# Expert stage of a graph and expert kernel: another branch on the number of tiles, gate share multiplied out of PSUM, empty slots without scatters

## The diff under test

`branch` gets a number of steps in place of `narrow` and finds the number of tiles by a tree of comparisons: four steps for the two products, two for the ReLU, the low half and the finish, one for the new `product` and the scatter. The first two operations of the finish become `product`, one operation for each tile: `x_down` times `share` (the gate's share with the scale taken out) plus `b2p` (the bias times the gate's share), which ScalarE makes after the ReLU of the quad. `meta` makes `share`. A skipped quad scatters nothing; all scatters count on one semaphore, and before the scatters of a quad GpSimd waits until all earlier ones have landed. GpSimd zeroes `x_res` at the start and sends one scatter out of bounds.

```diff
@@ route_vector, ahead of the low halves of the first expert's weights
+            for j in range(R5):
+                dve.wait_ge(s_scat[j], 16 * QT * (NQ // R5))
             dve.wait_ge(s_whi, 1)
@@ tile_counts
-            def branch(own, j, work, skip, narrow=False):
+            def branch(own, j, work, skip, steps=1):
+
                 if j == 0:
                     engine.reg_mov(own, word)
                 used = engine.snap(engine.snap(own) % 32) if j < SG else engine.snap(engine.snap(own) // 32)
-                with engine.If(used > j % SG * QT):
-                    if narrow:
-                        with engine.If(used > j % SG * QT + QT // 2):
-                            work(QT)
-                        with engine.Else():
-                            work(QT // 2)
-                    else:
-                        work()
-                with engine.Else():
-                    skip()
+                base = j % SG * QT
+
+                def between(low, high):
+                    if high - low == 1:
+                        return work(high * QT // steps) if high else skip()
+                    middle = (low + high + 1) // 2
+                    with engine.If(used > base + (middle - 1) * QT // steps):
+                        between(middle, high)
+                    with engine.Else():
+                        between(low, middle)
+
+                between(-1, steps)
@@ gpsimd
-                    branch(lows, j, work, skip)
+                    branch(lows, j, work, skip, 2)
 
                 def scatter(s, j, rnd):
 
-                    def work():
-                        for t in range(QT):
+                    def work(tiles):
+                        for t in range(tiles):
                             pool.indirect_dma_start(
                                 out, bass.IndirectOffsetOnAxis(ap=nodei[:, j, t:t + 1], axis=0),
-                                res[:, j % RR, t, :], None, bounds_check=bound, oob_is_err=False).then_inc(s_scat[j], 16)
-
-                    def skip():
-                        for t in range(QT):
-                            pool.indirect_dma_start(
-                                out, bass.IndirectOffsetOnAxis(ap=nodei[0:16, j, t:t + 1], axis=0),
-                                still[:, :], None, bounds_check=bound, oob_is_err=False
-                            ).then_inc(s_scat[j], 16)
+                                res[:, j % RR, t, :], None, bounds_check=bound, oob_is_err=False).then_inc(s_scat, 16)
+                        pool.reg_add(sent_now, sent_now, 16 * QT)
 
                     wait_count(pool, s_res, s + 1, ready)
-                    branch(sent, j, work, skip)
+                    pool.wait_ge(s_scat, sent_now)
+                    pool.sem_inc(s_landed, 1)
+                    branch(sent, j, work, lambda: None)
 
                 pool.wait_ge(s_row[0], 16)
-                nc.gpsimd.memset(still[:, :], 0.0).then_inc(s_still, 1)
-                pool.wait_ge(s_still, 1)
+                nc.gpsimd.memset(res[:, :, :, :], 0.0).then_inc(s_still, 1)
+                nc.gpsimd.memset(nowhere[:, :], N + 1).then_inc(s_still, 1)
+                pool.wait_ge(s_still, 2)
+                pool.indirect_dma_start(out, bass.IndirectOffsetOnAxis(ap=nowhere[:, :], axis=0), res[0:16, 0, 0, :], None,
+                                        bounds_check=bound, oob_is_err=False).then_inc(s_scat, 16)
+                pool.wait_ge(s_scat, 16)
+                pool.sem_inc(s_still, 1)
+                sent_now = counter(pool, "x_sent_now", 16)
@@ tensor
-                    branch(ups, j, work, skip, narrow=True)
+                    branch(ups, j, work, skip, QT)
...
-                            pe.wait_ge(s_yv, s * 7 - 6)
+                            pe.wait_ge(s_yv, (s - 1) * GUARD + 1)
...
-                    branch(downs, j, work, skip, narrow=True)
+                    branch(downs, j, work, skip, QT)
@@ scalar, hidden
-                            for m in (midf[:, c % MB, :], midh[:, j % 2, c, :]):
-                                ins = nc.scalar.activation(m, up[:, c % MB, :], ACT.Relu, bias=b1s[:, h, c:c + 1],
+                            for m in (midf[:, c % MB, cols], midh[:, j % 2, c, cols]):
+                                ins = nc.scalar.activation(m, up[:, c % MB, cols], ACT.Relu, bias=b1s[:, h, c:c + 1],
                                                            scale=MID_SCALE / (X_SCALE * W_SCALE))
                             ins.then_inc(s_mid, 1)
+                        act.wait_ge(s_w, expert(j, rnd) * 64 + 16)
+                        act.wait_ge(s_meta, s * META + META)
+                        if not (isinstance(s, int) and s < 2):
+                            act.wait_ge(s_yv, (s - 2) * GUARD + 1)
+                        for t in range(QT):
+                            ins = nc.scalar.activation(b2p[:, j % 2, t, :], b2s[:, h, :], ACT.Identity,
+                                                       scale=prob[:, j, t:t + 1])
+                        ins.then_inc(s_b2p, 1)
...
-                    branch(mids, j, work, skip)
+                    branch(mids, j, work, skip, 2)
@@ vector
-                        dve.wait_ge(s_scat[j], rnd * (16 * QT))
+                        dve.wait_ge(s_landed, s - RW + 2)
...
+                    dve.wait_ge(s_meta, s * META + 3)
+                    nc.vector.tensor_scalar(share[:, j, :], prob[:, j, :], 1.0 / (MID_SCALE * W_SCALE), None,
+                                            ALU.mult).then_inc(s_meta, 1)
...
+                def product(s, j, rnd):
+
+                    def work(tiles):
+                        dve.wait_ge(s_down, s + 1)
+                        dve.wait_ge(s_b2p, s + 1)
+                        if not (isinstance(s, int) and s == 0):
+                            dve.wait_ge(s_res, s)
+                        for t in range(tiles):
+                            ins = nc.vector.scalar_tensor_tensor(out=y[:, t, :], in0=down[:, t, :], scalar=share[:, j, t:t + 1],
+                                                                 in1=b2p[:, j % 2, t, :], op0=ALU.mult, op1=ALU.add)
+                        ins.then_inc(s_yv, 1)
...
+                    branch(firsts, j, work, skip)
 
                 def finish(s, j, rnd):
...
-                        dve.wait_ge(s_down, s + 1)
-                        dve.wait_ge(s_w, expert(j, rnd) * 64 + 16)
-                        then(1, nc.vector.scalar_tensor_tensor(
-                            out=yb[:, :, :], in0=down[:, :, :], scalar=1.0 / (MID_SCALE * W_SCALE),
-                            in1=b2s[:, j // SG, :].unsqueeze(1).broadcast_to((P, QT, D)), op0=ALU.mult, op1=ALU.add))
-                        then(2, nc.vector.tensor_tensor(y[:, :, :], yb[:, :, :],
-                                                        prob[:, j, :].unsqueeze(2).broadcast_to((P, QT, D)), ALU.mult))
...
+                        nc.vector.tensor_scalar(up1[:, some, :], y[:, some, :], 0.0, 1e4, ALU.is_gt, ALU.mult).then_inc(s_yv, 1)
+                        nc.vector.tensor_scalar(dn1[:, some, :], y[:, some, :], 0.0, -1e4, ALU.is_lt, ALU.mult).then_inc(s_yv, 1)
+                        then(4, nc.vector.tensor_scalar(fine[:, some, :], y[:, some, :], 0.0, 0.0, ALU.mult, ALU.is_equal))
+                        nc.vector.tensor_tensor(up1[:, some, :], up1[:, some, :], dn1[:, some, :], ALU.add).then_inc(s_yv, 1)
+                        wait_count(dve, s_yv, s * GUARD + 5, guard_seen, GUARD)
+                        then(6, nc.vector.copy_predicated(up1[:, some, :], fine[:, some, :], y[:, some, :]))
                         if not (isinstance(s, int) and s < RR):
 
-                            dve.wait_ge(s_scat[(j - RR) % RW], (rnd + j // RR) * (16 * QT))
-                        nc.vector.tensor_tensor(res[:, r, :, :], up1[:, :, :], row[:, j, :, 0:D],
+                            dve.wait_ge(s_landed, s - RR + 2)
+                        nc.vector.tensor_tensor(res[:, r, some, :], up1[:, some, :], row[:, j, some, 0:D],
                                                 ALU.add).then_inc(s_res, 1)
...
-                    branch(ends, j, work, skip)
-
-                walk(dve, [(take, 0), (norm, 0), (meta, 0), (split, 4), (finish, 3), (low_columns, 0)], NS, R8)
+                    branch(ends, j, work, skip, 2)
+
+                walk(dve, [(take, 0), (norm, 0), (meta, 0), (split, 4), (product, 3), (finish, 3), (low_columns, 0)], NS, R8)
```

More of the change, by code:

```diff
@@ L1605, in stage_experts @@
         MB = 4
+        GUARD, META = 6, 5
         w1h, w1l, w2h, w2l, b1s, words = halves.w1h, halves.w1l, halves.w2h, halves.w2l, halves.b1, halves.words
@@ L1619, in stage_experts @@
         nodei = sb("x_nodei", [P, RW, QT], I32)
-        yb = sb("x_yb", [P, QT, D], F32)
+        share = sb("x_share", [P, RW, QT], F32)
+        b2p = sb("x_b2p", [P, 2, QT, D], F32)
         y = sb("x_y", [P, QT, D], F32)
@@ L1625, in stage_experts @@
         res = sb("x_res", [P, RR, QT, D], F32)
```

(65 more changed lines are left out.)

## The computation

```python
logits = x @ gate_w + gate_b
probs = jax.nn.softmax(logits, axis=-1)
idx = jnp.argmax(probs, axis=-1)
prb = jnp.take_along_axis(probs, idx[:, None], axis=1)[:, 0]
...
buf = jnp.zeros((E, C, D)).at[idx, pos_safe].set(x, mode='drop')
hmid = jax.nn.relu(jnp.einsum('ecd,edf->ecf', buf, w1) + b1[:, None, :])
ybuf = jnp.einsum('ecf,efd->ecd', hmid, w2) + b2[:, None, :]
y_tok = ybuf[idx, pos_g] * (prb * kept)[:, None]
y = jnp.nan_to_num(y_tok, nan=0.0, posinf=10000.0, neginf=-10000.0)
...
x = x + y
```

## The kernel as it stood

| | |
|---|---|
| time, median of 3 | 2588.62 us (2586.04 to 2592.41) |
| profiled execution, its own time | 2580.72 us |
| its span | 2578.2 us |
| granted clock of TensorE, mean | 0.844 |
| PE busy | 1713.3 us (66%) |
| DVE busy | 1465.9 us (57%) |
| ACT busy | 692.6 us (27%) |
| POOL busy | 1731.1 us (67%) |

### One profiled run, no edit

How to read it: one execution, slowest core, us unless ns; L and a number is a source line. 1 busy time by engine, 2 the same in 40 slices (tenths; PEclk the granted TensorE clock), 3 DMA queues, 4 the chain that set the end, 5 groups by cost and what they waited for, 6 DMA issues and landing times. The chain is left out here.

```text
span 2578.2 us, 33045 instructions
## 1 busy us (share of the span) xinstructions
PE 1713.3 (66%) x9168; PEld 1043.1 (40%) x9169; DVE 1465.9 (57%) x4301; ACT 692.6 (27%) x1092; POOL 1731.1 (67%) x1716
## 2 busy tenths in 40 slices
PE   0055546565667667667678767675665879799983
PEld 0023223233333333333334334344553556566653
DVE  7897632655247425632642233236883886867893
ACT  6910000100010001000111111115663545365551
POOL 1177777777777777777777676732554777677874
PEclk9986678877888788788789899886667999999997
DMA  7644466545754665466356433326753211222030
GB/s 230 237 136 120 122 198 209 159 126 174 235 157 122 186 221 159 124 209 208 98 171 200 137 101 95 104 49 218 223 163 112 84 56 54 95 86 93 26 94 13
DMA packets 202397, 361.20 MB, mean 140 GB/s; under 512 B 62981, under 2 KB 126811, under 8 KB 202198
## 3 DMA queue, kind: packets, MB, share of 16 engines
q0 software_dynamic: 70016, 185.01, 24.3%
q1 hardware_dynamic: 130038, 172.60, 20.7%
q10 hardware_dynamic: 2144, 1.05, 0.2%
HBM read 291.08 MB, written 72.36 MB: 141 GB/s over the span
## 5 line engine op out<-in xcount | busy, mean ns | idle before, releaser
L773 POOL DMA_INDIRECT halves<-table,halves x1240 | 1186.9, 957 | 428.9 <-issue 362.5
L850 PE MATMUL e_sums<-halves 128*128 128x256 f16 x1920 | 359.7, 366 | 478.0 <-DMA halves<-table,halves 277.4
L850 PEld LDWEIGHTS e_sums<-halves 128*128 128x128 f16 x1920 | 239.1, 129 | 606.4 <-DMA halves<-table,halves 312.3
L1033 DVE SCALAR_TENSOR_TENSOR nodes<-e_sums,above,nodes 128x256 f32 (+1 forms) x161 | 77.4, 481 | 615.0 <-PE e_sums L850 398.8
L1718 POOL TENSOR_TENSOR x_midl<-x_midf,x_midh 128x512 f16<-128x512 f32 x200 | 292.7, 1491 | 88.5 <-ACT x_midh L1850 85.1
L956 ACT ACTIVATE e_hT<-e_up 128x1024 f32<-128x1024 f32 (+1 forms) x25 | 25.1, 1005 | 1076.0 <-PE e_up L899 1076.0
L1806 PE MATMUL x_down<-halves,x_midh 128*128 128x256 f16 x1472 | 248.9, 277 | 19.0 <-DVE x_yb L1941 12.3
L1782 PE MATMUL x_up<-x_xTh,halves 128*128 128x512 f16 (+1 forms) x800 | 231.3, 368 | 3.4 <-ACT x_midh L1850 2.3
L1097 DVE TENSOR_TENSOR counts<-counts,e_tally 128x490 f32 x220 | 159.5, 725 | 125.1 <-PE e_tally L878 117.5
L1806 PE MATMUL x_down<-halves,x_midl 128*128 128x256 f16 x736 | 203.7, 277 | 0.0
L907 PE MATMUL e_up<-e_hT,W1s 128*128 128x512 f32 (+1 forms) x400 | 181.8, 610 | 28.4 <-ACT e_hT L956 28.4
(11 more groups left out here) (218 smaller groups left out, 2619.3 us busy)
## 6 DMA issues: line engine op xcount, KB each, us to landing
w1f<-table SPq DMA_DIRECT2D x120, 512.0 KB, 4.5
halves<-table,halves POOLq DMA_INDIRECT x1240
slot_rows<-halves SPq DMA_DIRECT2D x64, 268.0 KB, 3.3
x_row<-slot_rows SPq DMA_DIRECT2D x32, 536.0 KB, 7.3
table<-halves SPq DMA_DIRECT2D x25, 512.0 KB, 3.0
counts<-in_x SPq DMA_DIRECT2D x24, 512.0 KB, 4.8
r_xin<-in_x SPq DMA_DIRECT2D x24, 512.0 KB, 5.1
out<-r_row SPq DMA_DIRECT2D x24, 512.0 KB, 3.2
```

Of the source, the lines that this page charges most:

```text
L773: pool.indirect_dma_start(got[:, r, t, :], None, table.rearrange("p h d -> (p h) d"), bass.IndirectOffsetOnAxis(ap=idx[:, r, t:t + 1], axi ...
L850: ins = nc.tensor.matmul(sums[:, place, 0:D], hot[:, place, t, :], got[:, r, t, half * D:(half + 1) * D], start=(t == 0 and half == 0), st ...
```

## Timing with the edit

The kernel now needs 2.0% more time.

| | before | after |
|---|---|---|
| time, median | 2587.05 us (2582.79 to 2592.41, 8 runs) | 2638.45 us (2631.98 to 2642.39, 8 runs) |
| ratio | 1 | 1.0197, 95% interval 1.0184 to 1.021 |
| span of the profiled execution | 2578.2 us | 2644.2 us |

A forecast was written before the change was run, and what follows sets the result against it. The prediction took the matrix engine to set the pace in the expert stage, busy for the whole 100 us shown. Its terms, 10 + 3 - 2 = 11 us slower, gave 2600 us, range 2587 to 2617.

The forecast's parts named there:

- the sum, 11 us: Whole kernel: 10 us for added tiles, plus 3 at the start, minus 2 at the end, 11 us slower.
- The reading of the condition: Matrix engine's branch: with u = used - base, u + 1 tiles (4 at most) from u = 0 up; no case loses one.
- Their cost: Matrix engine, expert stage: three added tiles, 15 us, partly hidden in 26 us of waits for x_xn; about 10 us stay.
- The rest of the change: VectorE: 2.45 us become four operations of perhaps 1.6 us, one small one added; four ScalarE operations fit into idle time.
- The start and the end: Zeroing x_res and one scatter first: perhaps 3 us lost; four empty scatters fewer, against landing waits: 2 us saved.
- The rival: Partial quads all u = 1, none empty at u = 0: no tile added, shorter VectorE chain, 2578 us; faster given 0.10.

## Looking back

### Why the prediction had the direction and missed the size

**The main cause.** The changed kernel is 51.4 us slower (2587.05 to 2638.45 us) mainly because the program of the matrix engine holds four versions of each product in place of two. With the old conditions on every engine, and everything else of the change in place, the kernel took 2579.19 us. With two versions added to the matrix engine's program that are never executed it took 2623.92 us, 44.7 us more; with the same comparisons but those two versions left empty, 2573.98 us (beside another set of runs of the kernel before; the ratios to before are 0.9972, 1.0135 and 0.9968). So neither the comparisons nor any work done is the cause, but the instructions that a taken branch has to pass. The trace shows them being fetched: 114 packets for 65 on the instruction queue in the expert stage. The matrix engine was idle for 42.6 us more, and its waits put down to "issue" (nothing that the profile shows was missing) or to its own queue grew from 9.3 to 70.0 us. After one empty quad it began 7.33 us after its input was ready. In rows of full quads it lost less at a time, but often: 22.6 us a quad on average for 21.7.

The Trainium skill, "Runtime: NRT & Kernel Launch", section "Instruction fetch mechanics", says that instructions come in blocks of 16 KiB, 256 instructions, ahead in sequence, and that "a taken branch whose target isn't in the current 2-page window forces a DMA fetch of the target page before execution can continue". The trace agrees on the size: 2.64 MB in 161 packets are 16.4 KB each. By that page, an estimate: the unused versions have 48 + 48 + 72 + 24 = 192 matmuls a quad, each with its weight load, so 1.5 blocks a quad and 48 blocks for 32 quads; the trace has 49 packets more. The same estimate for the stage with the old conditions gives 29 blocks for the 7,328 matmuls and weight loads that are executed, and 62 with the 8,544 that are jumped past; the trace has 65 packets. So the skipped blocks are fetched too, not only the target's.

**The step that failed** is the sum, 11 us. It had terms for tiles, for the start and for the end, and none for the length of the matrix engine's program. The diff showed it: the two calls with `narrow=True` became calls with `QT` steps, each step an unrolled copy of the product for its number of tiles. The kernel before had one sign that jumps can cost: a wait of 4.0 us put down to "issue" just where the loop jumps back, before the first quad of its second pass. The 44.7 us that were left out are larger than the whole sum of 11 us.

**The reading of the condition**, that `(middle - 1)` gives u + 1 tiles instead of u, so that tiles are added and not dropped, was right. Its count (perhaps two quads from two tiles to three, one empty quad from none to one) was a guess at the data, and it came true exactly, which is in part luck. **Their cost** was put at 15 us (5 us a tile; a full quad takes 21.7 us in a row of seven, so a tile is nearer 5.4 us), of which 10 would stay and the rest hide in the waits for the turned quad's input, x_xn. With the new tree on the matrix engine alone the kernel took 2632.47 us, 8.5 us above the one with the two unused versions: 15.0 us more busy time, 8.6 us less idle time. The size was nearly right, the hiding place was not: the waits for x_xn stayed at 31.7 us. The waits put down to "issue" or the engine's own queue shrank from 70.0 to 65.4 us, and those of the second product for VectorE from 16.1 to 12.6 us.

**The other engines' work on empty quads** had no term. With the new tree on them alone the kernel took 2581.7 us against 2579.19 us, the same within its interval. On top of the new tree of the matrix engine it makes the step from 2632.47 to 2638.45 us. The intervals of both steps are wider than the difference between them, so it is not shown that the second is larger, nor what it is made of.

**The rest of the change** was said to save little on VectorE. In the changed kernel the four operations out of PSUM take 1.66 us a quad as forecast (1.6), for 2.45 before. ScalarE's four operations for the bias, 524 ns each, had no run of their own. All of it, with no scatters for empty quads, makes the kernel 7.9 us faster (ratio 0.9972, 0.9958 to 0.9986).

**The start and the end** were put at 3 us lost and 2 us saved; no row gave the 3 us. From the first turning matmul to the first of the second product the stage takes 29.6 us before and 32.2 us after, but 30.5, 30.2 and 29.7 us in the three runs that have the same zeroing and only two versions of each product on the matrix engine, so at most 1 us of that stretch belongs to it. From the last second product to the end it is 35.6 us before and 27.9 us after: 7.7 us saved, not 2, with four scatters fewer as foreseen. With the old conditions on every engine, and so no scatter at all for empty quads, it is 24.8 us. The time from the last scatter's instruction to the end of the span is 12.0 us before and 11.5 us with the old conditions, but 2.4 us in the two kernels whose other engines use the new conditions. Why is open.

The steps of the runs, in sum: 7.9 us gained, then 44.7, 8.5 and 6.0 us lost, 51.3 us. That this meets the 51.4 us measured proves nothing by itself, as each step is taken from where the one before it ended.

**The rival**, that no tile is added and the time is 2578 us, fell on the first half: tiles were added. But its price was wrong as well. With the longer program and no tile added the kernel took 2623.92 us; only with the old conditions did it come near the rival's figure (2579.19 us). With the thresholds set right, and so two tiles fewer than before, the kernel was still 1.2% slower than before, for 2.0% with the wrong ones and their five tiles more. So the wrong thresholds cost some 0.8%, about 21 us, and the copies of the product more (44.7 us).

Whether the cost goes by the distance of each jump or by the total of the fetched blocks was not told apart (full quads lost some 0.9 us each, single gaps beside empty and partial quads were up to 11.52 us), and other places for the rarely taken versions were not tried.

### What to carry to other kernels

In this kernel a branch on a number known only on the chip was paid for by the unrolled instructions that it jumps past. Two more versions of 192 matmuls a quad cost 44.7 us, while the exact number of tiles would have saved two tiles of 5 us. Before adding a version, multiply its instructions by the number of times that it is passed, look at the instruction queue's packets and at the waits put down to "issue" at the jumps that are there already, and weigh that against the work that it saves; and try the conditions of the branch on small numbers by hand.

### What the runs showed of the hardware

- With two versions of each product added that were never executed, the packets of the instruction queue in the expert stage rose from 65 to 114, of 16.4 KB each, and the idle time of the matrix engine from 58.7 to 101.3 us.
- Between full quads most of the fetch is hidden, but not all. The 1067 matmuls of seven full quads in a row took 157 us in the changed kernel, and 152 us, without a gap, with the old conditions. The long gaps lie at partial and empty quads, up to 11.52 us each.
- The deeper tree of comparisons, with nothing in its unused branches, made no difference that can be seen (ratio to before 0.9968, for 0.9972 with the old conditions).
- Behind a long gap the granted clock was at its lower level. With the two unused versions the matrix engine stood idle for 6.88 us up to 2303.25 us; then it worked at 0.50 (1.2 GHz) until about 2306 us, and at 1.00 (2.4 GHz) again from 2308 us:

```profile
2302.00:2304.00 2.00, 0.75 (x4) 0.78 (x5) 0.00 (x0) 0.00 (x0) 0.00 (x0) 0.50 0.65 119
2304.00:2306.00 2.00, 2.00 (x9) 1.37 (x8) 0.00 (x0) 0.69 (x1) 0.00 (x0) 0.50 1.00 398
2306.00:2308.00 2.00, 2.00 (x7) 0.70 (x5) 1.64 (x3) 0.47 (x2) 0.00 (x0) 0.59 1.07 371
2308.00:2310.00 2.00, 2.00 (x11) 0.91 (x10) 0.88 (x3) 1.96 (x4) 0.79 (x1) 1.00 1.09 232
```

How much of the loss this makes is not shown. Over the stage the clock was 0.92 with the unused versions and 0.94 without (busy 545.03 and 538.12 us for equal matmuls), but the kernel before had 0.96 (529.27 us) with nearly the same idle time as the run at 0.94.
